# Inverse roots of 50 norms for each group of rows: nine VectorE steps, or one power on GpSimd in three pieces

## The chip, the cores and the metric

The kernel runs on all 8 cores of one Trainium2 chip. Each core computes 256 of the 2048 rows of the output and needs all 1024 rows of its batch for keys and values, so cores 0 to 3 work on the first batch and cores 4 to 7 on the second, with no exchange between them. The metric is the device time in microseconds of the slowest core. The engines are TensorE (PE), VectorE (DVE), ScalarE (ACT), GpSimd (POOL) and the DMA queue of SyncE (SP).

## The reference, cut to what matters

The computation is a transformer block in two halves. The first half is a layer norm, single-head causal attention over 1024 rows of 128 columns with only the 8 largest scores of a row kept, and a residual. The second half normalizes the result again, runs a 16-head causal attention with a root-mean-square norm on every head's query and key, and ends in a mixture of four small feed-forward networks. The norms that this case is about belong to the second attention:

```python
def _rms(x, w):
    return x * jax.lax.rsqrt(jnp.mean(x * x, axis=-1, keepdims=True) + EPS) * w
h = _rms(x, n1_w)                                  # x is the layer-normed input here
q = _rms(heads(wq), qn_w)                          # 16 heads of 8 columns: 16 norms a row
k = _rms(heads(wk), kn_w)
v = heads(wv)
...
ao = jnp.einsum('bhqk,bhkd->bhqd', attn, v)
```

## The kernel before, in words

The 1024 rows of a core's batch are 8 tiles of 128 rows, and two tiles make a group, so there are four groups (0 to 3). For each group there are 50 norms on each of the 128 partitions: 16 heads of keys of the first tile, 16 heads of keys of the second, 16 heads of the core's own queries, and 2 norms of the rows themselves. They stand in the tile `val[:, g, 0:50]`, and their inverse roots in `inv[:, g, 0:50]`.

The order of the whole program is written out by hand in the string SCHEDULE. Each word is an item (a kind and a number), every engine walks the same list and issues the items that are its own, in that order. So an engine's queue is first in, first out, and an item that waits holds everything behind it on its engine. The dictionary SIDE says for some kinds which engine takes which number.

The items around the change, for group g, in their order of dependence:

- `z` (VectorE, L786 to L794) computes mean and variance of the rows after the first attention, `zc` (L466) subtracts the mean (VectorE for groups 0, 1 and 3, GpSimd for group 2), `zT`, `kq` and `v` are the products on TensorE, `takez` (L649, L650) and `takekq` (L656, L657) the copies out of PSUM on ScalarE.
- `rms` (VectorE) has 11 steps for each group. Step 0 (L803) sums the squares by head, step 1 (L810) turns the sums into scaled means with the epsilon, and steps 2 to 10 are `inverse_root` (L446 to L459): a first guess by a shift and an integer subtraction and two polynomial corrections, nine small operations of 50 columns, each of which waits for the one before. The number is KAPPA times the norm, since the two corrections leave out a factor that the scale makes up for.
- `kn` (L475, L479) multiplies the heads by their inverse roots: group 0 on VectorE, groups 1 to 3 on GpSimd. `takeV` (L676, ScalarE) scales the values by the last two.
- `hi` (L661, ScalarE), `r1` (L485: GpSimd for groups 0, 2 and 3, VectorE for 1), `mid` (L664, ScalarE), `lo` (L490, L491: VectorE for group 0, GpSimd for the others), `moreh` and `more` (L498, L500, L826, L827) split the scaled heads into three bf16 parts, and `keyT`, `qT` (L1152, TensorE) transpose them. `takeK` and `takeQ` (L505, L515) copy these out.
- `m` (L1174, TensorE) and `mr` (L837, VectorE) find the largest score of each row and head from group 0 on; `most` (L850, L853) stores it.

Other VectorE work stands between the steps of `rms` in the list: `x1` (L774), `stats` (L778) and the thirteen steps of `y` (L861 to L873), which hold an inverse root of their own on 2 columns (tile `sn`). GpSimd's list before the change has only `select` (L584), `zc.2`, `kn`, `r1` and `lo` after its constants and two additions (L565 to L573). One matter of numbers: `rms.0` to `rms.10` of the list are the 11 steps of group 0, `rms.11` to `rms.21` those of group 1, and so on.

Of the kernel before, what the change touches and what calls it, by code (L numbers as in the profile page):

```python
# [166 lines left out]
r1.1 keyT.0@3 takeO.1 z.15 qT.0@4 moreh.1 mid.1 rms.22 zT.3@5 takeK.0 lo.1 takeQ.0 keyT.1@0 takez.3 rms.23 more.1 y.0 takeK.1 keyT.2@1 rms.24 y.1
rms.25 kq.3@3 y.2 rms.26 takeK.2 y.3 rms.27 y.4 keyT.3@0 rms.28 y.5 rms.29 y.6 takekq.3 v.3@4 rms.30 y.7 rms.31 y.8 qT.1@1 rms.32 y.9 takeK.3 kn.2
y.10 rms.33 m.0@6 y.11 rms.34 takeQ.1 y.12 rms.35 mr.0 hi.2 m.1@0 takeV.2 r1.2 rms.36 most.0 m.2@6 moreh.2 rms.37 most.1 mr.1 qT2.0@5 takeQ2.0 rms.38
mr.2 m.3@2 mid.2 lo.2 rms.39 more.2 m.4@0 rms.40 most.2 mr.3 qT.2@5 keyT.4@6 takeQ.2 rms.41 most.3 mr.4 keyT.5@7 qT2.1@2 takeQ2.1 rms.42 takeK.4 m.5@0  # L170
rms.43 takeK.5 s2.0@2 takeV.3 kn.3 most.4 mr.5 e2.0 s2.1@6 m.6@4 hi.3 most.5 s2.2@2 mr.6 e2.1 qT2.2@0 r1.3 v2.0@1 most.6 e2.2 takeQ2.2 m.7@4 most.7
mid.3 moreh.3 v2.1 s2.3@2 mr.7 lo.3 qT2.3@0 e2.3 m.8@6 takeQ2.3 more.3 v2.2 mr.8 m.9@2 qT.3@0 mr.9 keyT.6@4 keyT.7@5 takeK.6 takeQ.3 s2.4@2 takeK.7
v2.3 s2.5@6 e2.4 sums.0 m.10@4 most.8 most.9 e2.5 s2.6@0 mr.10 m.11@2 e2.6 back.0@6 v2.4@7 mr.11 m.12@0 s2.7@4 v2.5 inverse.0 mr.12 e2.7 m.13@2 v2.6
qT2.4@4 mr.13 v2.7 m.14@0 takeQ2.4 mr.14 m.15@4 most.10 heads.0 m.16@0 most.11 mr.15 qT2.5@6 takeQ2.5 mr.16 m.17@2 s2.8@4 sums.1 s2.9@0 e2.8 mr.17
m.18@6 e2.9 most.12 back.1@2 mr.18 v2.8@3 m.19@4 most.13 inverse.1 s2.10@0 heads.1 v2.9 mr.19 e2.10 qT2.6@2 m.20@6 takeQ2.6 s2.11@0 mr.20 v2.10 e2.11
m.21@4 aoT.0@2 s2.12@6 mr.21 takeA.0 s2.13@0 e2.12 v2.11 most.14 s2.14@4 most.15 e2.13 qT2.7@2 v2.12 takeQ2.7 e2.14 s2.15@0 v2.13 e2.15 s2.16@4
proj.0@2 e2.16 v2.14 x2.0 s2.17@0 v2.15 base.0 s2.18@6 e2.17 x2.1 v2.16@2 sums.2 s2.19@4 e2.18 x2.2 s2.20@0 x2.3 x2.4 e2.19 v2.17 x2.5 s2.21@6 x2.6
e2.20 v2.18 x2.7 x2.8 s2.22@4 e2.21 x2.9 v2.19 x2.10 e2.22 s2.23@0 x2.11 v2.20 x2.12 e2.23 v2.21 s2.24@4 back.2@3 e2.24 s2.25@0 inverse.2 v2.22 e2.25
heads.2 xfT.0@6 v2.23 v2.24 takeF.0 s2.26@0 s2.27@4 e2.26 v2.25 s2.28@6 e2.27 gate.0@3 s2.29@0 logits.0 v2.26 e2.28 logits.1 hb.0@3 logits.2 v2.27
e2.29 logits.3 v2.28 logits.4 act.0 logits.5 v2.29 logits.6 hb.1@0 win.0 hb.2@1 sums.3 hb.3@4 win.1 back.3@2 win.2 win.3 act.1 win.4 act.2 inverse.3  # L180
gtanh.0 hb.4@0 act.3 heads.3 hb.5@1 silu.0 act.4 weights.0 weights.1 aoT.1@2 hb.6@0 act.5 weights.2 hb.7@3 takeA.1 weights.3 act.6 hb.8@1 weights.4
act.7 weights.5 silu.1 proj.1@2 weights.6 act.8 hb.9@3 weights.7 x2.13 hb.10@0 weights.8 base.1 act.9 hb.11@1 x2.14 act.10 warm.0@2 weights.9 act.11
hb.12@3 x2.15 weights.10 hb.13@0 x2.16 glu.0 act.12 hb.14@1 x2.17 act.13 down.0@4 x2.18 glu.1 act.14 warm.1 x2.19 out.0 warm.2 warm.3 x2.20 warm.4
x2.21 x2.22 warm.5 x2.23 warm.6 x2.24 warm.7 x2.25 warm.8 down.1@3 xfT.1@0 down.2@1 out.1 takeF.1 down.3@2 out.2 gate.1@0 hb.15@3 out.3 hb.16@4
logits.7 act.15 hb.17@1 logits.8 act.16 hb.18@2 logits.9 act.17 hb.19@0 logits.10 act.18 logits.11 logits.12 hb.20@1 silu.2 act.19 logits.13 hb.21@3
win.5 gtanh.1 act.20 hb.22@0 win.6 act.21 win.7 hb.23@1 act.22 win.8 silu.3 hb.24@0 win.9 act.23 weights.11 weights.12 hb.25@2 act.24 weights.13
# [1126 lines left out]
```

## Time and profile before

| | us |
|---|---|
| median of 3 runs (lowest, highest) | 128.09 (126.55, 128.34) |
| the profiled execution | 128.27 |
| span of its slowest core, core 7 | 126.4 |
| spans of the eight cores | 123.1 to 126.4 |
| busy on core 7: PE, DVE, ACT, POOL | 108.9, 101.0, 76.8, 24.9 |

The span is the time from the first to the last instruction of a core; the profiled execution's own time holds 1.9 us more around it. Busy time is the sum over an engine's instructions, and an engine that is idle is waiting for another or for its own sequencer. All rows below are of core 7 unless a row names another.

### The profile page before, as it was taken

Reading aid. Unit: us, or ns where it says so; the run is one execution under the profiler, and the core shown is the slowest. Engines: PE = TensorE matmul, PEld = TensorE weight load, DVE = VectorE, ACT = ScalarE, POOL = GpSimd, SP = SyncE. Lnnn points to the kernel's source line nnn. Section 1 sums busy time; section 2 is a strip of 40 time slices with the busy share of each in tenths; the row PEclk is TensorE's granted clock in tenths of the full one; section 3 lists DMA queues with packets and bytes.
Section 4 is the critical chain, followed back from the end, with each engine's and each line's share of the span. In section 5 each row is a group of like instructions: output and inputs, shape, how many; then the busy total and the mean of one; then the engine's idle time right before and its main releaser. Section 6 shows DMA issues by size and latency. Waiting matters only on the chain.

```text
span 126.4 us, 3169 instructions; the slowest of 8 cores (123.1 to 126.4 us)
## 1 busy us (share of the span) xinstructions
PE 108.9 (86%) x1061; PEld 81.9 (65%) x1061; DVE 101.0 (80%) x378; ACT 76.8 (61%) x175; POOL 24.9 (20%) x51
## 2 busy tenths in 40 slices
PE   4239899999799979888856989988999999999991
PEld 4127464766799978787544556535465677999891
DVE  5359845999998999997999998989873823885883
ACT  4012366778778695778827838325677888861650
POOL 7301304047207334312232510000000000000000
PEclk9999999999999999968999999999999999999999
DMA  2898200000000000000000000000000000000000
GB/s 37 185 338 295 118 0 3 0 0 0 5 3 0 5 0 3 0 5 3 0 0 0 0 5 0 5 0 0 0 5 3 0 8 5 0 5 0 21 0 21
DMA packets 1439, 3.40 MB, mean 27 GB/s; under 512 B 144, under 2 KB 656, under 8 KB 1424
## 3 DMA queue, kind: packets, MB, share of 16 engines
q1 hardware_dynamic: 1136, 2.87, 7.4%
q10 hardware_dynamic: 288, 0.34, 1.3%
...
HBM read 3.08 MB, written 0.13 MB: 25 GB/s over the span
## 4 chain that ended last, share of the span: by engine, by line
PE 51%; DVE 31%; issue 7%; DMA 6%; ACT 3%; DVEq 0%
PE ps L1204 8%; PE ps L1194 7%; DVE mx L837 7%; PE ps L1241 6%; DMA w<-in_wts 6%; PE ps L1174 5%; PE ps L1022 4%; DVE m L749 3%; PE ps L1114 3%; PE ps L1152 3%; PE ps L1085 2%; DVE repl L756 2%; PE ps L1136 2%; PE ps L1220 2%; PE ps L1251 1%
## 5 line engine op out<-in xcount | busy, mean ns | idle before, releaser
L837 DVE TENSOR_REDUCE mx<-ps 128x1 f32<-128x768 f32 (+3 forms) x22 | 24.4, 1119 | 2.6 <-PE ps L1176 2.5
L688 ACT ACTIVATE pt<-ps 128x512 f32<-128x512 f32 (+3 forms) x30 | 19.4, 682 | 7.7 <-PE ps L1194 3.8
L1174 PE MATMUL ps<-kst,qst 128*128 128x512 bf16 (+1 forms) x48 | 13.3, 345 | 2.0 <-DVE mx L837 1.0
L1194 PE MATMUL ps<-qst,kst 128*128 128x128 bf16 (+3 forms) x120 | 13.8, 231 | 0.8 <-issue 0.4
L1204 PE MATMUL ps<-pt,vg 128*32 128x128 f32 (+3 forms) x240 | 13.2, 304 | 0.0
L1194 PEld LDWEIGHTS ps<-qst,kst 128*128 128x128 bf16 x120 | 9.3, 98 | 5.3 <-issue 1.9
L1114 PE MATMUL ps<-vo,pselT 128*128 128x128 f32 x72 | 9.6, 278 | 0.7 <-DVE xs L774 0.7
L584 POOL TENSOR_TENSOR psel<-prob,repl 128x512 f32<-128x512 f32 (+3 forms) x4 | 7.0, 1748 | 13.4 <-ACT prob L634 13.4
L1152 PE MATMUL ps<-identb,pad 128*128 128x128 bf16 x96 | 7.1, 229 | 2.5 <-DVE pad L827 2.5
L1114 PEld LDWEIGHTS ps<-vo,pselT 128*128 128x128 f32 x72 | 8.7, 192 | 0.9 <-DVE xs L774 0.8
L1101 PE MATMUL ps<-xT,qT 128*128 128x512 f32 (+3 forms) x24 | 9.2, 497 | 0.0
L1152 PEld LDWEIGHTS ps<-identb,pad 128*128 128x128 bf16 x96 | 6.2, 104 | 3.6 <-issue 3.5
L749 DVE MAX8 m<-ps 128x8 f32<-128x128 f32 (+7 forms) x8 | 6.1, 762 | 3.0 <-PE ps L1103 3.0
L1176 PE MATMUL ps<-cst,identb 128*128 128x256 bf16 x32 | 8.4, 272 | 0.0
L712 ACT ACTIVATE hid<-ps 128x128 f32<-128x128 f32 x22 | 5.7, 278 | 4.1 <-PE ps L1241 4.0
L1174 PEld LDWEIGHTS ps<-kst,qst 128*128 128x128 bf16 x48 | 3.6, 97 | 6.2 <-issue 3.0
L1196 PE MATMUL ps<-cst,identb 128*128 128x64 bf16 x64 | 7.4, 193 | 0.0
L1204 PEld LDWEIGHTS ps<-pt,vg 128*32 128x32 f32 x240 | 5.0, 108 | 3.3 <-issue 1.1
L525 ACT COPY qst<-ps 64x256 bf16<-64x256 bf16 x12 | 4.4, 364 | 3.8 <-PE ps L1160 3.7
L505 ACT COPY kst<-ps 128x1024 bf16<-128x1024 bf16 x5 | 5.1, 1012 | 2.5 <-PE ps L1152 2.5
L634 ACT ACTIVATE prob<-ps,negm 128x128 f32<-128x128 f32 (+7 forms) x8 | 5.8, 736 | 0.4 <-DVE repl L756 0.4
L756 DVE MATCH_REPLACE8 repl<-m,ps 128x128 f32<-128x128 f32 (+7 forms) x8 | 6.0, 748 | 0.0
...
## 6 DMA issues: line engine op xcount, KB each, us to landing
...
out<-xo SPq DMA_DIRECT2D x2, 64.0 KB, 1.6
...
```

Of the source, the lines that this page charges most:

```text
L688: nc.scalar.activation(pt[:, n % NPT, :, 0:wdt], two("s2", n, 2 * CH).rearrange("p (n q) -> p n q", n=4)[:, :, 0:wdt], ACT.Exp, scale=floa ...
L749: v.max(m8[:, n, :], two("scores", n, P * (n + 1))).then_inc(topped, 1)
L756: v.match_replace(out=repl[:, n % 2, 0:wdt], in_to_replace=m8[:, n, :], in_values=two("scores", n, wdt), imm_value=MARK).then_inc(chosen, 1)
L837: v.tensor_reduce(mx[:, g, p:p + np_], two("m", n, np_ * keys).rearrange("p (n k) -> p n k", n=np_), AX_X, ALU.max).then_inc(m_reduced, 1)
L1101: last = mm(bank[:, 0:wdt], qT[:, n * P:(n + 1) * P], xT[:, k0:k0 + wdt], start=True, stop=not diag)
L1114: last = mm(bank_of(what, n)[:, 0:D], pselT[:, n % 2, kb * P:(kb + 1) * P], vo[:, kb, :], start=(kb == 0), stop=(kb == n))
L1152: last = nc.tensor.transpose(bb[:, p * P:(p + 1) * P], pad[:, g, i, 2 * p:2 * p + 2, :].rearrange("p a c -> p (a c)"), identb[:])
L1174: last = mm(both[:, at:at + wdt], ql, kst[:, p + i, k0:k0 + wdt], start=True, stop=not diag)
L1176: last = mm(both[:, at + wdt - 2 * P:at + wdt], identb[:], mask_q, start=False, stop=True)
L1194: last = mm(bank[:, 0:wdt], kst[:, p, kb * P:(kb + 1) * P], ql, start=True, stop=not diag)
L1204: last = mm(bank[32 * i:32 * i + 32, c0:c0 + wdt], vg[:, kb, 4 * quad + i, :], pt[:, n % NPT, i, 0:wdt], start=first, stop=final)
L1241: last = mm(bank_of(what, n)[:, 0:P], wt, rr, start=(q == 0), stop=(q == nr - 1))
```

## The change

The nine steps of `inverse_root` are dropped for the 50 norms of each group, 36 VectorE instructions in all, and `rms` has 2 steps for each group instead of 11. A new item `unit` on GpSimd raises `val` to the power -0.5 in three instructions of 16, 16 and 18 columns (a `tensor_tensor` with a tile that holds -0.5), and both readers of `inv` wait for all three. KAPPA is dropped from the numbers that go into these norms. The inverse roots of `ln`, `y` and `x2` stay as they are. In SCHEDULE the steps `rms.2` to `rms.10` of each group are taken out, `unit.g` stands right behind the second step, and the rest keeps its order. A memset of the exponent tile is added to GpSimd's constants.

```diff
 LN = ROOT + 7
-RMS = ROOT + 2
+RMS = 2
+UNITS = ((0, H), (H, 2 * H), (2 * H, NV))
...
-x1.5 stats.5 zT.1@0 rms.0 takeT.6 z.8 rms.1 z.9 v.0@1 rms.2 takez.1 z.10 rms.3 own.0@2 z.11 rms.4 zc.2 rms.5 kq.1@0 rden.7 rms.6 takeO.0 rms.7 rms.8
-turn.7@2 takekq.1 rms.9 rms.10 kn.0 v.1@4 takeV.0 av.6@0 takeT.7 rms.11 rms.12 rms.13 hi.0 rms.14 rms.15 moreh.0 zT.2@1 r1.0 rms.16 x1.6 rms.17
-stats.6 av.7@0 rms.18 rms.19 mid.0 rms.20 rms.21 takez.2 lo.0 kn.1 takeV.1 more.0 kq.2@1 x1.7 stats.7 v.2@2 hi.1 z.12 own.1@0 takekq.2 z.13 zc.3 z.14
+x1.5 stats.5 zT.1@0 rms.0 takeT.6 z.8 rms.1 unit.0 z.9 v.0@1 takez.1 z.10 own.0@2 z.11 zc.2 kq.1@0 rden.7 takeO.0 turn.7@2 takekq.1 kn.0 v.1@4 takeV.0
+av.6@0 takeT.7 rms.2 rms.3 unit.1 hi.0 moreh.0 zT.2@1 r1.0 x1.6 stats.6 av.7@0 mid.0 takez.2 lo.0 kn.1 takeV.1 more.0 kq.2@1 x1.7 stats.7 v.2@2 hi.1
...
         def scale_heads(eng, g):
-            eng.wait_ge(rms_step, RMS * (g + 1))
+            eng.wait_ge(unit_ready, len(UNITS) * (g + 1))
...
+            pool.memset(minus_half[:], -0.5).then_inc(half_ready, 1)
...
+            pool.wait_ge(half_ready, 1)
             for what, n in ORDER:
+                if what == "unit":
+                    pool.wait_ge(rms_step, RMS * (n + 1))
+                    for a, b in UNITS:
+                        pool.tensor_tensor(inv[:, n, a:b], val[:, n, a:b], minus_half[:, a:b], ALU.pow).then_inc(unit_ready, 1)
...
                 elif what == "takeV":
-                    act.wait_ge(rms_step, RMS * (n + 1))
+                    act.wait_ge(unit_ready, len(UNITS) * (n + 1))
...
                     if i == 1:
-                        ins = v.tensor_scalar(ua[:, bt], mv[:, bt, 1], LN_EPS, KAPPA * RMS_EPS, ALU.add, ALU.mult)
+                        ins = v.tensor_scalar(ua[:, bt], mv[:, bt, 1], LN_EPS, RMS_EPS, ALU.add, ALU.mult)
                     if i == 2:
-                        ins = v.scalar_tensor_tensor(out=val[:, g, 3 * H:NV], in0=mv[:, bt, 1], scalar=KAPPA, in1=ua[:, bt], op0=ALU.mult, op1=ALU.add)
+                        ins = v.tensor_tensor(val[:, g, 3 * H:NV], mv[:, bt, 1], ua[:, bt], ALU.add)
...
-                        ins = v.scalar_tensor_tensor(out=three, in0=three, scalar=KAPPA / HD, in1=epsu[:, g].unsqueeze(2).to_broadcast([P, 3, H]),
+                        ins = v.scalar_tensor_tensor(out=three, in0=three, scalar=1.0 / HD, in1=epsu[:, g].unsqueeze(2).to_broadcast([P, 3, H]),
                                                      op0=ALU.mult, op1=ALU.add)
-                    if i >= 2:
-                        ins = inverse_root(v, i - 2, inv[:, g], val[:, g], scr[:])
                     ins.then_inc(rms_step, 1)
```

## Rows read from the trace of the kernel before

**Rows 1.** The page's 40 slices of the span: VectorE's busy share in tenths.
```profile
DVE  5359845999998999997999998989873823885883
```

**Rows 2.** Busy time by stretch: length, then each engine's busy us, clock, DMA share.
```profile
40.00:50.00 10.00, 9.29 (x86) 8.76 (x84) 9.47 (x36) 7.21 (x20) 4.59 (x6) 1.00 0.01 2
59.00:76.00 17.00, 13.28 (x155) 8.58 (x153) 16.34 (x38) 10.72 (x26) 5.30 (x8) 1.00 0.00 1
```

**Rows 3.** The chain that ended last, in order of time: start, us, what.
```profile
41.14 0.21 DVE inv L446
...
60.73 0.73 DVE inv L448
```

**Rows 4.** VectorE in order of time, groups 0 and 1: start, us, instruction.
```profile
40.05 0.98 DVE L810 SCALAR_TENSOR_TENSOR val<-val,epsu 128x48 f32<-128x48 f32 x1
...
43.46 0.56 DVE L475 TENSOR_TENSOR kq<-kq,inv 128x384 f32<-128x384 f32 x1
44.06 0.29 DVE L479 TENSOR_TENSOR kq<-kq,nqk 128x128 f32<-128x128 f32 x1
...
44.84 0.21 DVE L810 SCALAR_TENSOR_TENSOR val<-val,epsu 128x48 f32<-128x48 f32 x1
...
45.78 0.81 DVE L452 TENSOR_TENSOR scr<-scr,val 128x50 f32<-128x50 f32 x1
...
47.94 0.42 DVE L490 TENSOR_TENSOR pad<-kq,pad 128x256 bf16<-128x256 f32 x1
...
49.65 0.34 DVE L774 SCALAR_TENSOR_TENSOR xs<-ps,rden,xs 128x128 f32<-128x128 f32 x1
```

**Rows 5.** GpSimd in order of time, the work around groups 0 and 1.
```profile
38.60 2.36 POOL L584 TENSOR_TENSOR psel<-prob,repl 128x1024 f32<-128x1024 f32 x1 [6.14 <-ACT prob L634]
40.95 1.18 POOL L466 TENSOR_SCALAR tmp<-xs,mv 128x128 f32<-128x128 f32 x2
45.54 0.98 POOL L485 TENSOR_TENSOR kq<-kq,pad 128x384 f32<-128x384 f32 x1 [3.41 <-ACT pad L661]
48.10 0.97 POOL L475 TENSOR_TENSOR kq<-kq,inv 128x384 f32<-128x384 f32 x1 [1.59 <-DVE inv L459]
```

**Rows 6.** GpSimd's instructions by line and shape: busy us, mean ns, idle before.
```profile
L565 POOL TENSOR_TENSOR nqk<-head_in 128x8 f32<-128x8 f32 x1 | 0.2, 203 | 4.5 <-DMA head_in<-in_head 4.5
L568 POOL TENSOR_TENSOR bvo<-bvo,head_in 128x128 f32<-128x128 f32 x1 | 0.4, 407 | 3.2 <-ACT bvo L615 3.2
```

**Rows 7.** ScalarE in order of time, from the copy of `kq` to `mid.0`.
```profile
42.72 0.47 ACT L657 COPY kq<-ps 128x384 f32<-128x384 f32 x1
43.51 0.63 ACT L676 ACTIVATE vg<-ps,inv 128x128 f32<-128x128 f32 x2 [0.32 <-issue]
...
44.92 0.53 ACT L661 CAST pad<-kq 128x384 bf16<-128x384 f32 x1
...
46.55 0.51 ACT L664 CAST pad<-kq 128x384 bf16<-128x384 f32 x1
```

**Rows 8.** VectorE in order of time, groups 2 and 3.
```profile
56.54 0.84 DVE L458 SCALAR_TENSOR_TENSOR sn<-sn 128x2 f32<-128x2 f32 x1
...
59.59 1.23 DVE L837 TENSOR_REDUCE mx<-ps 128x4 f32<-128x1024 f32 x1 [0.78 <-PE ps L1176]
...
62.84 0.20 DVE L452 TENSOR_TENSOR scr<-scr,val 128x50 f32<-128x50 f32 x1
62.95 1.22 DVE L837 TENSOR_REDUCE mx<-ps 128x2 f32<-128x1024 f32 x1
```

**Rows 9.** PE on core 7 in one 2-us stretch: length, busy, clock, DMA.
```profile
56.00:58.00 2.00, 2.00 (x15) 0.50 0.01 4
```

**Rows 10.** Span and mean granted TensorE clock of two cores of different batches.
```profile
core 2: 125.2 us, clock 0.996
...
core 7: 126.4 us, clock 0.986
```

**Rows 11.** The page's DMA issues, the smallest: KB each, us to landing.
```profile
out<-xo SPq DMA_DIRECT2D x2, 64.0 KB, 1.6
```

More of the change, by code:

```diff
@@ L167 @@
[L167 to L186, printed above, removed]
@@ L187 @@
-hb.26@1 weights.14 act.25 hb.27@3 weights.15 act.26 hb.28@0 weights.16 act.27 down.4@2 glu.2 act.28 down.5@1 weights.17 glu.3 hb.29@0 weights.18
-down.6@3 weights.19 act.29 weights.20 weights.21 down.7@0 out.4 out.5 out.6 out.7
+x1.5 stats.5 zT.1@0 rms.0 takeT.6 z.8 rms.1 unit.0 z.9 v.0@1 takez.1 z.10 own.0@2 z.11 zc.2 kq.1@0 rden.7 takeO.0 turn.7@2 takekq.1 kn.0 v.1@4 takeV.0
+av.6@0 takeT.7 rms.2 rms.3 unit.1 hi.0 moreh.0 zT.2@1 r1.0 x1.6 stats.6 av.7@0 mid.0 takez.2 lo.0 kn.1 takeV.1 more.0 kq.2@1 x1.7 stats.7 v.2@2 hi.1
@@ new lines @@
+z.12 own.1@0 takekq.2 z.13 zc.3 z.14 r1.1 keyT.0@3 takeO.1 z.15 qT.0@4 moreh.1 mid.1 rms.4 zT.3@5 takeK.0 lo.1 takeQ.0 keyT.1@0 takez.3 rms.5 unit.2
+more.1 y.0 takeK.1 keyT.2@1 y.1 kq.3@3 y.2 takeK.2 y.3 y.4 keyT.3@0 y.5 y.6 takekq.3 v.3@4 y.7 y.8 qT.1@1 y.9 takeK.3 kn.2 y.10 rms.6 m.0@6 y.11 rms.7
+unit.3 takeQ.1 y.12 mr.0 hi.2 m.1@0 takeV.2 r1.2 most.0 m.2@6 moreh.2 most.1 mr.1 qT2.0@5 takeQ2.0 mr.2 m.3@2 mid.2 lo.2 more.2 m.4@0 most.2 mr.3
+qT.2@5 keyT.4@6 takeQ.2 most.3 mr.4 keyT.5@7 qT2.1@2 takeQ2.1 takeK.4 m.5@0 takeK.5 s2.0@2 takeV.3 kn.3 most.4 mr.5 e2.0 s2.1@6 m.6@4 hi.3 most.5
@@ new lines @@
+s2.2@2 mr.6 e2.1 qT2.2@0 r1.3 v2.0@1 most.6 e2.2 takeQ2.2 m.7@4 most.7 mid.3 moreh.3 v2.1 s2.3@2 mr.7 lo.3 qT2.3@0 e2.3 m.8@6 takeQ2.3 more.3 v2.2
+mr.8 m.9@2 qT.3@0 mr.9 keyT.6@4 keyT.7@5 takeK.6 takeQ.3 s2.4@2 takeK.7 v2.3 s2.5@6 e2.4 sums.0 m.10@4 most.8 most.9 e2.5 s2.6@0 mr.10 m.11@2 e2.6
+back.0@6 v2.4@7 mr.11 m.12@0 s2.7@4 v2.5 inverse.0 mr.12 e2.7 m.13@2 v2.6 qT2.4@4 mr.13 v2.7 m.14@0 takeQ2.4 mr.14 m.15@4 most.10 heads.0 m.16@0
+most.11 mr.15 qT2.5@6 takeQ2.5 mr.16 m.17@2 s2.8@4 sums.1 s2.9@0 e2.8 mr.17 m.18@6 e2.9 most.12 back.1@2 mr.18 v2.8@3 m.19@4 most.13 inverse.1 s2.10@0
@@ new lines @@
+heads.1 v2.9 mr.19 e2.10 qT2.6@2 m.20@6 takeQ2.6 s2.11@0 mr.20 v2.10 e2.11 m.21@4 aoT.0@2 s2.12@6 mr.21 takeA.0 s2.13@0 e2.12 v2.11 most.14 s2.14@4
+most.15 e2.13 qT2.7@2 v2.12 takeQ2.7 e2.14 s2.15@0 v2.13 e2.15 s2.16@4 proj.0@2 e2.16 v2.14 x2.0 s2.17@0 v2.15 base.0 s2.18@6 e2.17 x2.1 v2.16@2
+sums.2 s2.19@4 e2.18 x2.2 s2.20@0 x2.3 x2.4 e2.19 v2.17 x2.5 s2.21@6 x2.6 e2.20 v2.18 x2.7 x2.8 s2.22@4 e2.21 x2.9 v2.19 x2.10 e2.22 s2.23@0 x2.11
+v2.20 x2.12 e2.23 v2.21 s2.24@4 back.2@3 e2.24 s2.25@0 inverse.2 v2.22 e2.25 heads.2 xfT.0@6 v2.23 v2.24 takeF.0 s2.26@0 s2.27@4 e2.26 v2.25 s2.28@6
@@ new lines @@
+e2.27 gate.0@3 s2.29@0 logits.0 v2.26 e2.28 logits.1 hb.0@3 logits.2 v2.27 e2.29 logits.3 v2.28 logits.4 act.0 logits.5 v2.29 logits.6 hb.1@0 win.0
+hb.2@1 sums.3 hb.3@4 win.1 back.3@2 win.2 win.3 act.1 win.4 act.2 inverse.3 gtanh.0 hb.4@0 act.3 heads.3 hb.5@1 silu.0 act.4 weights.0 weights.1
+aoT.1@2 hb.6@0 act.5 weights.2 hb.7@3 takeA.1 weights.3 act.6 hb.8@1 weights.4 act.7 weights.5 silu.1 proj.1@2 weights.6 act.8 hb.9@3 weights.7 x2.13
+hb.10@0 weights.8 base.1 act.9 hb.11@1 x2.14 act.10 warm.0@2 weights.9 act.11 hb.12@3 x2.15 weights.10 hb.13@0 x2.16 glu.0 act.12 hb.14@1 x2.17 act.13
@@ new lines @@
+down.0@4 x2.18 glu.1 act.14 warm.1 x2.19 out.0 warm.2 warm.3 x2.20 warm.4 x2.21 x2.22 warm.5 x2.23 warm.6 x2.24 warm.7 x2.25 warm.8 down.1@3 xfT.1@0
+down.2@1 out.1 takeF.1 down.3@2 out.2 gate.1@0 hb.15@3 out.3 hb.16@4 logits.7 act.15 hb.17@1 logits.8 act.16 hb.18@2 logits.9 act.17 hb.19@0 logits.10
+act.18 logits.11 logits.12 hb.20@1 silu.2 act.19 logits.13 hb.21@3 win.5 gtanh.1 act.20 hb.22@0 win.6 act.21 win.7 hb.23@1 act.22 win.8 silu.3 hb.24@0
+win.9 act.23 weights.11 weights.12 hb.25@2 act.24 weights.13 hb.26@1 weights.14 act.25 hb.27@3 weights.15 act.26 hb.28@0 weights.16 act.27 down.4@2
@@ L189 @@
+glu.2 act.28 down.5@1 weights.17 glu.3 hb.29@0 weights.18 down.6@3 weights.19 act.29 weights.20 weights.21 down.7@0 out.4 out.5 out.6 out.7
 """
@@ L285, in build @@
         inv = sb("inv", [P, NG, NV])
-        scr = sb("scr", [P, NV])
+        minus_half = sb("minus_half", [P, NV])
         pad = sb("pad", [P, NG, 3, H, SLOT], BF16)
@@ L372, in build @@
         rms_step = sem("rms_step")
+        half_ready = sem("half_ready")
+        unit_ready = sem("unit_ready")
         hi_ready = sem("hi_ready")
```

## The prediction

> **What bounds the kernel now.** I read the slices of the page first, then the busy time by stretch, then the chain of waits, and last each engine's instructions in order of time. The slices show VectorE at nine tenths almost without a break from the sixth slice to the 27th, the stretch in which all four groups of norms are worked [rows 1]. The stretches say it in time: of the 10 us from 40 to 50, VectorE is busy for 9.47 and GpSimd for 4.59, and of the 17 us from 59 to 76 it is 16.34 and 5.30 [rows 2]. The chain runs over the root steps themselves, from the first step of group 0 at 41.14 to a step of group 3 at 60.73 [rows 3]. So what is taken from VectorE in these stretches is worth its time, if what replaces it isn't longer. One more thing is to be seen before costing anything: GpSimd's work makes VectorE longer. L810 on 48 columns takes 0.98 us at 40.05 and 0.21 at 44.84 [rows 4]; the first ends at 41.03, and GpSimd's `select` ends at 40.96 [rows 5]. L452 takes 0.81 at 45.78, with GpSimd's L485 running from 45.54 to 46.52. A VectorE operation with two operands in SBUF stands still until the GpSimd instruction under way ends; the reductions from PSUM (L837, 1.22 and 1.23) show nothing of it [rows 8].
>
> **What is removed, and what it was worth.** In group 0 the nine steps fill, with three steps of `z` and a reciprocal between them, the 2.43 us from the end of L810 (40.05 + 0.98 = 41.03) to `kn.0` at 43.46 [rows 4]. In group 1 they stand between L810's end (44.84 + 0.21 = 45.05) and `lo.0` at 47.94, 2.89 us that hold `x1.6` and `stats.6` too. In group 2 they alternate with the steps of `y`, which is itself a chain of dependent steps and goes on without them. It ends ahead of an idle of 0.78 us before the first `mr` at 59.59 [rows 8], so I give that group nothing. In group 3 the steps stand between long reductions and cost their distance to the next one: L452 at 62.84, L837 at 62.95, so 0.11 us. Eight of them fall into the saturated stretch, 8 x 0.11 = 0.9, and one with some waiting of its own makes it **1.0 us gained**. The 0.73 of L448 at 60.73 [rows 3] is mostly such a standstill, and I don't count it: `most.0`, next in the list, is there to take it over.
>
> **What is added.** Three powers for a group, together U. No row shows a power. From below: an elementwise instruction of 8 columns takes 0.203 us, of 128 columns 0.407 [rows 6], of 1024 columns 2.36 [rows 5], so (2.36 - 0.407) / 896 = 2.2 ns a column and 0.13 fixed. Three pieces of a plain operation would then be 3 x 0.13 + 50 x 0.0022 = 0.5 us. From above: a power is a logarithm, a product and an exponential. I take that as twice the nine steps of the root, 18 steps. Were each a whole instruction of 0.2, U would be 3 x 18 x 0.2 = 10.8 us. Between these ends I take 18 steps inside one instruction, each at the price a column has in the rows: 3 x 0.13 + 50 x 18 x 0.0022 = **2.4 us**. It is an estimate; the 18 is my choice, and everything below hangs on it.
>
> The Trainium skill, GPSIMD Engine Reference, section 7, says that a chain of dependent fp32 operations costs 4 cycles an element for each link. At the clock of its section 1 (1.2 GHz) the same 18 steps would be 60 ns a column, an estimate of U = 3.4 us, and the time by it would be 131.2. No run here shows it.
>
> **The path, step by step, with U = 2.4.** GpSimd starts 0.09 us behind the result it waits for: `hi.0` ends at 44.92 + 0.53 = 45.45 [rows 7] and `r1.0` starts at 45.54 [rows 5]. So `unit.0` runs from 41.1 to 43.5. Nothing of VectorE's list hides it beyond three small steps, since `kn.0` stands in front of all else and waits. At 43.5 two things are released at once: `kn.0` on VectorE, and `zc.2`, two instructions of 1.18 us together, which stood at 40.95 before [rows 5] and is queued behind `unit.0` now. By the standstill above, `kn.0` is held for about half of that to all of it, and ends near 45.3 instead of 44.06 + 0.29 = 44.35. The two `rms` steps of group 1 follow with the 0.70 they needed before (44.35 to 45.05) and end at 46.0. `unit.1` takes GpSimd from 46.1 to 48.5, and there it is ahead of `r1.0`, whose input is ready long before, at 45.45. `r1.0` runs to 49.5 instead of 46.52, `mid.0` on ScalarE to 50.1 instead of 47.06. `lo.0` on VectorE, which before waited not for `mid.0` but for the last root steps and started at 47.94, starts at 50.2. It is held by `kn.1` as before (that one started at 48.10, into the middle of `lo.0`, [rows 5]), so `x1.7` moves from 49.65 [rows 4] by about 2.2 us, and with it the rest: group 1's split, group 3's input and the first `m`. Both powers lie one behind the other on this path, so **each us of U costs about 2**. `unit.2` and `unit.3` are covered: by the `y` steps and the idle 0.78, and by the reductions of `mr`; if that cover were gone, each would cost U. `unit.2` can hold the two-operand steps of `y`, as L458 on 2 columns took 0.84 at 56.54 [rows 8]; the same idle takes it. The extra memset and the scalar changes of `z` cost nothing: GpSimd waits 4.5 us for its first input [rows 6], and the number of instructions is the same.
>
> **Sum.** 128.27 (the profiled execution) + 2.2 - 1.0 = 129.4. That execution is 0.2 above the median of the runs, so 129.2 against 128.09: slower by 0.9%, which is no more than a measurement of this kernel can tell, as I take 2% (2.6 us, so 125.5 to 130.7) for that.
>
> **Rival 1, a cheap power.** With U = 1, `unit.0` ends at 42.1, `zc.2` at 43.3, and `kn.0` is done before `kq.1` is there (copied at 42.72 + 0.47 = 43.19, [rows 7]). From here ScalarE leads: its 0.32 of idle before the values goes, `hi.0` ends at 45.2, `r1.0` behind `unit.1` (44.1 to 45.1) ends at 46.2, and `lo.0` starts at about 46.85, 1.1 earlier, with 0.3 less of standstill. Gain 1.4 + 1.0 = 2.4, time 125.9, against the median 125.7. A still shorter power gives hardly more, since ScalarE sets the pace. But core 7 has something else to lose: from 56 to 58 its granted clock is 0.50, the 1.2 GHz level, while TensorE had been idle in pieces before [rows 9], and it is 1.2 us longer than core 2, whose clock average is higher [rows 10]. Both halves of the gain together would give 124.5. The balance between gain and loss is at U = 1.9. For it: GpSimd is busy for under half the stretch. Against it: a price under 1 us needs a power that costs little more than an addition.
>
> **Rival 2, a dear power: `unit.0` and `unit.1` in series take over the path.** The mechanism is the one above, its place is `kn.0` and `r1.0`, its price 2 us for each us of U over 2.4. It decides from U = 3.1, where 129.2 + 1.4 passes 130.7. U = 3.6 gives 131.6, U = 4.5 gives 133.4, the upper end of 10.8 would give 146. For it: `r1.0` is already late on this path and stands directly behind the power. Also, a larger gap in front of TensorE could let more cores fall to the lower clock, which on core 7 costs the 1.2 us.
>
> **Rival 3, the first power is a special one.** If something must be fetched before the first power, `unit.0` alone is longer. The shortest fetch in the page is 1.6 us from issue to landing [rows 11]. It lies on the path once: 129.2 + 1.6 = 130.8. Against it: the first elementwise instruction of GpSimd took only 0.203 [rows 6]. The Trainium skill, GPSIMD Engine Reference, section 2.1, gives about 6 us for the first call of a freshly loaded kernel on GpSimd; by that the time would be 135.2. The row of the first addition doesn't show such a cost.
>
> **How the numbers follow.** Forecast (U from 1.6 to 3.1, its own range 127.6 to 130.6): 0.38. Rival 1 (U under 1.6): 0.28, of which 0.22 passes 2%, because the clock's 1.2 us is likely to go with it in part. Rival 2: 0.28. Rival 3: 0.06. So faster 0.22, within 2% 0.38 + 0.06 = 0.44, slower 0.34. The time is the forecast's, 129.2. The range reaches into rival 1 with both halves of its gain nearly full (124.7) and into rival 2 up to U = 4.5 (133.4), and leaves out the dearest powers, about 1 in 10, and a little below.
>
> **What would show it.** The rows of the three powers give U at once; everything else follows from whether it is above or below 1.9. Right: `kn.0` starts within 0.3 us of 43.5, `zc.2` and `kn.0` start together with a long L475, `r1.0` starts directly at the end of `unit.1`, near 48.5, and the first `mr` of group 0 moves from 59.59 to about 61.8, while the stretch from it to the end of group 3's split is 1 us shorter. Wrong: a `unit` that ends before `kq.1` is copied (then ScalarE bounds the stretch), VectorE reductions that lengthen under a power, or a first `mr` that doesn't follow `x1.7`, which would mean that the path between them has slack that I took for none. If the slowest core is no longer core 7, or its clock stays full, 1.2 us of the difference belong to the clock and not to the steps.

## The result, and the profile after

The changed kernel takes 154.78 us (median of 4 runs, 154.53 to 155.09), the kernel before 128.13 in its 4 runs (126.55 to 128.34). The ratio is 1.214, with a 95% interval of 1.2074 to 1.2206: **slower by 21%**, or by 26.7 us. The forecast was 129.2 and its range ended at 133.4. The slowest core of the profiled execution is core 7 again, with a span of 152.8 us instead of 126.4, so the two traces can be laid side by side.

The slices of the page and the shares of the chain come first. The slice of the 40 is 3.8 us long here.

```profile
DVE  6288479998600500867920067998998754288683
POOL 7104023530999999339999980410000000000000
PEclk9999999999996559569965555999999999999999
...
PE 43%; POOL 25%; DVE 14%; issue 7%; DMA 4%; ACT 4%; DVEq 0%; ACTq 0%; POOLq 0%
```

VectorE, which stood at nine tenths almost without a break [rows 1], now has slices of 0 where GpSimd has its nines, and GpSimd holds a quarter of the chain. The groups by line and shape give the price that the prediction had no row for (behind the count: busy us, mean ns of one, idle before).

```profile
L582 POOL TENSOR_TENSOR inv<-val,minus_half 128x16 f32<-128x16 f32 x8 | 23.1, 2904 | 1.5 <-DVE val L817 1.2
L582 POOL TENSOR_TENSOR inv<-val,minus_half 128x18 f32<-128x18 f32 x4 | 12.8, 3212 | 0.0
```

A power on 16 columns takes 2.90 us, on 18 columns 3.21. Three pieces are **U = 8.97 us**, where the prediction took 2.4. The chain that ended last shows that this isn't hidden anywhere. It holds all four groups' powers (start, us, what):

```profile
40.65 8.98 POOL inv L582 x3
...
51.32 0.37 POOL inv L582
51.69 2.52 issue
54.21 6.07 POOL inv L582 x2
...
68.48 8.96 POOL inv L582 x3
77.52 0.86 POOL kq L476
78.45 0.45 POOL kq L480
78.90 8.88 POOL inv L582 x3
87.78 0.87 POOL kq L486
```

What VectorE does meanwhile is told by four of its instructions (start, us, instruction; in brackets the idle time before it and what ended it):

```profile
49.65 0.56 DVE L476 TENSOR_TENSOR kq<-kq,inv 128x384 f32<-128x384 f32 x1 [8.49 <-POOL inv L582]
...
61.73 0.51 DVE L491 TENSOR_TENSOR pad<-kq,pad 128x256 bf16<-128x256 f32 x1 [9.90 <-ACT pad L671]
...
70.15 0.16 DVE L453 TENSOR_TENSOR sn<-sn 128x2 f32<-128x2 f32 x1
...
89.23 0.23 DVE L831 COPY pad<-pad 128x256 bf16<-128x256 bf16 x1 [12.01 <-ACT pad L671]
```

The first is `kn.0`, behind `unit.0`. The second is `lo.0`: it names ScalarE's `mid.0`, which waits for `r1.0`, which is queued behind `unit.1` on GpSimd. The fourth is `more.2`, which waits in the same way through `mid.2` and `r1.2` for `unit.3`, 12.01 us. The third, a step of `y` in the middle of `unit.2` (68.48 to 77.44), has two operands in SBUF and its ordinary 0.16 us; of that more below.

The two halves of the loss can be read from one line of each trace, the 22 reductions `mr` (minimum, median and maximum ns, first and last start). The first is the kernel before on core 7, the second the changed one.

```profile
L837 DVE TENSOR_REDUCE mx<-ps x22: 944/1210/1225, 59.6 to 93.6; 128x1 f32<-128x768 f32 x8, 128x1 f32<-128x1024 f32 x8, 128x2 f32<-128x1024 f32 x4, 128x4 f32<-128x1024 f32 x2
```
```profile
L842 DVE TENSOR_REDUCE mx<-ps x22: 944/1211/1225, 73.1 to 120.0; 128x1 f32<-128x768 f32 x8, 128x1 f32<-128x1024 f32 x8, 128x2 f32<-128x1024 f32 x4, 128x4 f32<-128x1024 f32 x2
```

The first reduction comes 13.5 us later, the stretch from first to last takes 46.9 instead of 34.0, 12.9 more, and from the last one to the end it is 32.8 in both. 13.5 + 12.9 = 26.4, the whole difference of the spans. By the chain the first half is due to groups 0 and 1 and the second to groups 2 and 3; that is a reading of one trace so far, and the experiments test it.

### The profile page after: what moved, and what is told of

Read it like the earlier page. It is cut to its first block, busy times and chain, and to the rows that moved or that the text cites. A ratio compares the mean times of both kernels' runs of the same rounds, so it can differ in the third digit from the quotient of the medians.

```text
span 152.8 us, 3140 instructions; the slowest of 8 cores (150.3 to 152.8 us)
## 1 busy us (share of the span) xinstructions
PE 114.7 (75%) x1055; PEld 87.2 (57%) x1061; DVE 94.8 (62%) x342; ACT 76.4 (50%) x175; POOL 60.9 (40%) x64
## 4 chain that ended last, share of the span: by engine, by line
PE 43%; POOL 25%; DVE 14%; issue 7%; DMA 4%; ACT 4%; DVEq 0%; ACTq 0%; POOLq 0%
POOL inv L582 22%; PE ps L1209 7%; PE ps L1199 6%; PE ps L1246 5%; DMA w<-in_wts 4%; PE ps L1179 4%; PE ps L1027 3%; DVE m L756 3%; DVE mx L842 2%; PE ps L1090 2%; PE ps L1157 2%; PE ps L1119 2%; PE ps L1141 1%; DVE repl L763 1%; PE ps L1181 1%
## 5 line engine op out<-in xcount | busy, mean ns | idle before, releaser
L582 POOL TENSOR_TENSOR inv<-val,minus_half 128x16 f32<-128x16 f32 (+1 forms) x12 | 35.8, 3007 | 1.4 <-DVE val L817 1.2
L1157 PE MATMUL ps<-identb,pad 128*128 128x128 bf16 x96 | 8.5, 257 | 7.8 <-POOL pad L492 7.2
L1209 PE MATMUL ps<-pt,vg 128*32 128x128 f32 (+3 forms) x240 | 13.2, 304 | 0.0
L1157 PEld LDWEIGHTS ps<-identb,pad 128*128 128x128 bf16 x96 | 7.4, 118 | 9.3 <-issue 9.1
L1119 PE MATMUL ps<-vo,pselT 128*128 128x128 f32 x72 | 11.3, 311 | 0.0
L1181 PE MATMUL ps<-cst,identb 128*128 128x256 bf16 x32 | 9.7, 309 | 1.9 <-ACT qst L516 1.7
L1027 PE MATMUL ps<-ident,tmp 128*128 128x128 f32 x16 | 4.7, 376 | 7.8 <-POOL tmp L467 6.7
L1119 PEld LDWEIGHTS ps<-vo,pselT 128*128 128x128 f32 x72 | 10.3, 223 | 0.1
L671 ACT CAST pad<-kq 128x384 bf16<-128x384 f32 x4 | 2.1, 515 | 15.4 <-POOL kq L486 15.4
L1141 PE MATMUL ps<-w,zTs 128*128 128x128 f32 x24 | 4.3, 324 | 5.2 <-ACT epsu L657 5.2
L1027 PEld LDWEIGHTS ps<-ident,tmp 128*128 128x128 f32 x16 | 2.4, 169 | 9.5 <-issue 7.7
```

The costliest lines, as they stand in the source:

```text
L582: pool.tensor_tensor(inv[:, n, a:b], val[:, n, a:b], minus_half[:, a:b], ALU.pow).then_inc(unit_ready, 1)
L1027: return nc.tensor.transpose(dst, src, ident[:])
L1119: last = mm(bank_of(what, n)[:, 0:D], pselT[:, n % 2, kb * P:(kb + 1) * P], vo[:, kb, :], start=(kb == 0), stop=(kb == n))
L1157: last = nc.tensor.transpose(bb[:, p * P:(p + 1) * P], pad[:, g, i, 2 * p:2 * p + 2, :].rearrange("p a c -> p (a c)"), identb[:])
L1181: last = mm(both[:, at + wdt - 2 * P:at + wdt], identb[:], mask_q, start=False, stop=True)
L1209: last = mm(bank[32 * i:32 * i + 32, c0:c0 + wdt], vg[:, kb, 4 * quad + i, :], pt[:, n % NPT, i, 0:wdt], start=first, stop=final)
```

## The experiments

**Theory S**: the price of the power is the whole cause. All four powers lie in series on the path, each with its 8.97 us less what slack its place has. **Rivals**: the new order or the hand-overs between engines cost something themselves; a power holds VectorE's operations; groups 2 and 3 are covered, as the prediction had it; TensorE's lower clock in the gaps is a good part of it. In all variants the readers of `inv` wait for what writes it, as in the two kernels. The variants are one program with switches, and the diffs below are shortened to what they change in effect. The four kernels marked "one run" have no interval. The table gives, beside the time, the median over the eight cores of the first `mr` and of the stretch from the first to the last one.

| kernel | us | before, same chip | first `mr` | to the last `mr` |
|---|---|---|---|---|
| before | 128.13 | | 57.9 | 33.7 |
| the change | 154.78 | 128.13 | 71.9 | 46.9 |
| before, and powers and products at the end of GpSimd's list (one run) | 130.99 | 127.6 | 57.9 | 33.9 |
| plain products instead of powers | 125.75 | 127.6 | 55.5 | 34.3 |
| same, and a memset of 1.8 us ahead | 131.59 | 127.6 | 61.5 | 33.9 |
| same, and a power of 8 columns ahead | 127.44 | 127.7 | 57.3 | 34.1 |
| one power of 50 columns | 152.96 | 127.6 | 70.9 | 46.0 |
| power for groups 0, 1 (one run) | 142.45 | 127.08 | 72.7 | 33.8 |
| power for groups 2, 3 (one run) | 140.28 | 127.08 | 57.2 | 47.4 |
| power for group 3 (one run) | 134.35 | 127.08 | 58.0 | 41.1 |
| group 3's root on GpSimd in plain steps | 127.41 | 127.08 | 57.5 | 33.6 |
| the change, TensorE given more than its gaps hold | 164.10 | 127.7 | 74.7 | 54.0 |
| the change, TensorE kept busy | 153.68 | 127.89 | 72.3 | 45.1 |

From the start of the last `mr` to the end the median is 32.8 us in every kernel of the table but the third, where it is 34.5. So the two columns hold the other differences, up to which core is the slowest.

### What a power costs

```diff
+            pool.tensor_tensor(bout[:, at:at + cols], val[:, 0, 0:cols], bexp[:, 0:cols], ALU.pow)   # 1, 8, 16, 50 columns, and others
```

> The kernel before, with a row of instructions added at the end of GpSimd's list, where GpSimd is idle from about 73 us on: powers on 1, 8, 16 and 50 columns of the norms to -0.5, 16 columns of a constant 1.7 to -0.5, 16 columns of the norms to 2.0, products on 16 and 50 columns, a scalar product on 50, and three products of 1024 columns. Nothing reads their results. In the changed kernel 16 columns took 2.90 us and 18 took 3.21, so 154 ns a column and 0.44 fixed. Theory A (a software routine per column, whatever the numbers): 1 column 0.6, 8 columns 1.7, 16 columns 2.9, 50 columns 8.1 us, and the constant and the exponent 2.0 take the same 2.9. Theory B (the cost is in the numbers): the constant or the exponent 2.0 is shorter by over 0.3 us. Products: 16 columns 0.2, 50 columns 0.25. The time stays that of before, 128, as the work stands off the path. While the powers run (about 21 us) VectorE operations with two operands in SBUF keep their length if a power doesn't hold them, and are longer by whole powers if it does; while the three wide products run they are longer by up to 2.4 us.

GpSimd by line and shape, where the names tell the operands (`bsrc` holds 1.7, `btwo` 2.0, `bexp` -0.5); then the line of the tile that `bexp` powers and products write, with minimum, median and maximum ns:

```profile
L648 POOL TENSOR_TENSOR bout<-val,btwo 128x16 f32<-128x16 f32 x1 | 2.9, 2902 | 0.0
L648 POOL TENSOR_TENSOR bout<-bsrc,bexp 128x16 f32<-128x16 f32 x1 | 2.9, 2900 | 0.0
...
L648 POOL TENSOR_TENSOR bout<-val,bexp 128x8 f32<-128x8 f32 x1 | 1.7, 1651 | 0.0
...
L648 POOL TENSOR_TENSOR bout<-val,bexp 128x1 f32<-128x1 f32 x1 | 0.6, 579 | 0.1
...
L648 POOL TENSOR_TENSOR bout<-val,bexp x6: 223/1115/8335, 73.1 to 92.3; 128x16 f32<-128x16 f32 x2, 128x50 f32<-128x50 f32 x2, 128x1 f32<-128x1 f32 x1, 128x8 f32<-128x8 f32 x1
```

1 column takes 0.58 us, 8 take 1.65, 16 take 2.90, 50 take 8.34. That is 0.42 us and **0.158 us a column** (from 1 to 50: 7.76 / 49), and neither a constant base (2.900) nor another exponent (2.902) is more than 4 ns from the norms' own 2.904 in the changed kernel: theory A, and theory B falls. The shortest of the six, 0.223, is the product of 16 columns. The single run was 130.99 us instead of the expected 128. Two VectorE rows of core 2, the slowest, show where half of the 3.4 us went:

```profile
84.87 0.18 DVE L914 SCALAR_TENSOR_TENSOR pad<-mx,pad 128x8 bf16<-128x8 f32 x1
...
94.90 1.82 DVE L914 SCALAR_TENSOR_TENSOR pad<-mx,pad 128x8 bf16<-128x8 f32 x1
```

The first lies beside the power of 50 columns (78.1 to 86.4), the second beside the wide products (from 92.93): a standstill of 1.6 us, and the end behind the last `mr` is 1.7 us longer in the median of the cores, 34.5 instead of 32.8. On core 2 it is 35.9; there the granted clock was 0.57 from 98 to 102, where core 0 kept 1.00. In both TensorE had been busy for only 2.5 of the 4 us before; why one fell and the other didn't is open.

### A plain product in its place

```diff
-    pool.tensor_tensor(inv[:, n, a:b], val[:, n, a:b], minus_half[:, a:b], ALU.pow)
+    pool.tensor_tensor(inv[:, n, a:b], val[:, n, a:b], minus_half[:, a:b], ALU.mult)
```

> The changed kernel with a product in place of the power in the same three instructions (so the inverse roots are left out and the numbers after them are others). My model of the path (nothing but U counts) with U = 0.5: 125.7, and 124.5 if the slowest core keeps its clock. The rival (the order of the changed kernel, or the cross-engine hand-overs, cost something themselves, and the power is not the whole of the 26 us): 128 or more.

125.75 us, ratio 0.9839 (0.9769 to 0.991). The same list, the same semaphores, the same three instructions (the inverse roots are left out), and the kernel is 1.9 us faster than the one before on that chip. That is under the 2% that the prediction asks of a change, but slower it isn't. So whatever the order and the hand-overs cost is less than the removed steps gave, and the rival (128 or more) falls: everything between 125.75 and 154.78 comes with the operation. Part of the 1.9 us can be TensorE's clock, since no core of this execution shows less than 0.999 and core 7 of the kernel before had 0.986 [rows 10]; the medians over the cores in the table depend less on it. GpSimd and VectorE of its slowest core, core 5:

```profile
41.20 0.58 POOL L601 TENSOR_TENSOR inv<-val,minus_half 128x16 f32<-128x16 f32 x3
41.76 1.25 POOL L478 TENSOR_SCALAR tmp<-xs,mv 128x128 f32<-128x128 f32 x2
44.20 0.57 POOL L601 TENSOR_TENSOR inv<-val,minus_half 128x16 f32<-128x16 f32 x3 [1.20 <-DVE val L850]
45.21 0.92 POOL L502 TENSOR_TENSOR kq<-kq,pad 128x384 f32<-128x384 f32 x1 [0.44 <-ACT pad L700]
...
41.87 0.66 DVE L492 TENSOR_TENSOR kq<-kq,inv 128x384 f32<-128x384 f32 x1 [0.16 <-POOL inv L601]
...
58.29 0.63 DVE L890 TENSOR_SCALAR pad<-mx 128x8 bf16<-128x8 f32 x1
...
62.10 0.88 DVE L890 TENSOR_SCALAR pad<-mx 128x8 bf16<-128x8 f32 x1
```

U is 0.58 us. `kn.0` follows after 0.16 us of idle and takes 0.66 with `zc.2` beside it: the hold by `zc.2` that the prediction priced at 0.6 to 1.2 us is 0.1. `r1.0` waits for ScalarE and no longer for GpSimd, as rival 1 said. The total met rival 1's 125.7, but not by its terms. The first `mr` is 2.4 us earlier, where 1.4 was expected, and the reductions that should be 1.0 shorter are 0.6 longer: the steps of group 3 are gone, but L890 (`most.0` and `most.2`) now takes 0.63 and 0.88 beside GpSimd's `r1.2` (57.97 to 58.88) and `kn.3` (62.08 to 62.93). The same two in the kernel before, core 7:

```profile
61.38 0.17 DVE L850 TENSOR_SCALAR pad<-mx 128x8 bf16<-128x8 f32 x1
...
65.01 0.17 DVE L850 TENSOR_SCALAR pad<-mx 128x8 bf16<-128x8 f32 x1
```

### The forecast's own U, with two kinds of delay

```diff
+    pool.memset(slow[:, 0:2048], 0.0)            # first of the two kernels
+    pool.tensor_tensor(slow[:, 16 * n:16 * n + 8], val[:, n, 0:8], minus_half[:, 0:8], ALU.pow)   # second
     for a, b in UNITS:
         pool.tensor_tensor(inv[:, n, a:b], val[:, n, a:b], minus_half[:, a:b], ALU.mult)
```

> As the one before, with a memset of 2048 columns in front of the three products of each group, which makes U about 2.2 us and reads nothing. It tests the forecast's own sum at the U that it assumed. Forecast's model (two units on the path, 2 us for each us of U, and 1.0 back): 128.8. Rival that the changed trace suggests (all four units lie in series on the path, one behind the other on GpSimd and through what waits for it): the slope from the run before is near 4, so the time is 4 x 1.7 = 6.8 us above it, near 132.5.

> The run with plain products, with one power of 8 columns into a tile that nobody reads in front of each group's three products (1.65 us, so U = 2.2 as in the run with the memset), to have the delay without what the memset does to VectorE (a tensor_scalar of 1.58 us and a copy of 1.88 beside it). Theory H (a power holds no VectorE operation, a memset does): every group costs 1.65 less its slack, which the run with plain products shows as 0.4 for unit.0 (ScalarE's copy), 0.4 for unit.1, over 1.65 for unit.2 and 0.7 for unit.3, so about 3.4 us over 125.75 at most: 128.5 to 129.2, which is also what the forecast's sum gives at that U (128.8). Rival (the memset's holds are not what made the other run long, the delay itself is): 131.6 as there.

With the memset the time is 131.59, ratio 1.0312 (1.0219 to 1.0405); with the power of 8 columns, which delays as much to within 0.2 us, it is 127.44, ratio 0.9967 (0.994 to 0.9993). One U of 2.2 to 2.4, two times 4 us apart. The first one is spoilt as a test of a delay, and its trace tells why (core 2, GpSimd and then VectorE):

```profile
40.94 1.81 POOL L599 MEMSET slow<- 128x2048 f32 x1
...
54.26 1.82 POOL L599 MEMSET slow<- 128x2048 f32 x1 [0.33 <-DVE val L850]
...
41.19 1.58 DVE L833 TENSOR_SCALAR epsu<-val 128x2 f32<-128x2 f32 x1
...
54.25 1.88 DVE L867 COPY pad<-pad 128x128 bf16<-128x128 bf16 x1
...
60.52 2.09 DVE L913 TENSOR_SCALAR ys<-xo,mo,sn 128x128 f32<-128x128 f32 x2
```

A tensor_scalar on 2 columns that takes 0.17 us elsewhere took 1.58 and ended with the memset; the copy likewise (0.19 elsewhere), and the last step of `y`, right ahead of the first `mr`, took 2.09 instead of 0.60 beside a memset from 60.67 to 62.47. Beside the power of 8 columns (40.97 to 42.62 in the other kernel, core 0) the same tensor_scalar took its ordinary time:

```profile
41.22 0.17 DVE L833 TENSOR_SCALAR epsu<-val 128x2 f32<-128x2 f32 x1
```

So theory H holds in kind: the memset holds VectorE, the power doesn't. In size it was too dear: 1.65 us of delay in each group cost 1.7 us in all, not 2.8 to 3.4, and nearly all of it at the first `mr` (55.5 to 57.3). Groups 2 and 3 cost nothing at this U (34.3 to 34.1).

### One piece instead of three

```diff
-UNITS = ((0, H), (H, 2 * H), (2 * H, NV))
+UNITS = ((0, NV),)
```

> The changed kernel with one power of 50 columns instead of three of 16, 16 and 18. Theory A (fixed cost of 0.44 us each, four units in series): 2 x 0.44 x 4 = 3.5 us shorter, 151.3. Rival (the pieces let VectorE work in between, and one long power holds it): the same or longer than 154.8.

152.96 us, ratio 1.1977 (1.1881 to 1.2072) against 1.214 for the change: 1.6% of 128 is 2.1 us, though the two intervals lie end to end. The expected 3.5 us were too many. The instruction takes 8.36 us where the three took 8.97, so 0.61 less, where two fixed costs of 0.42 would have made it 0.84: the price isn't quite a straight line. Four times 0.61 is 2.4, and the first `mr` and the stretch behind it are 1.0 and 0.9 us shorter. The rival falls: three pieces gained nothing for VectorE, they cost.

### Which groups pay

```diff
-MODES = "RRRR"     # nine VectorE steps in every group
+MODES = "PPRR"     # the power in groups 0 and 1; in two more kernels "RRPP" and "RRRP"
```

> The power for groups 0 and 1 only, the nine VectorE steps kept for groups 2 and 3. Theory S (a group's power lies on the path with what is left of it over its slack): from the run with plain products (groups 0 and 1 had 1.4 us of its gain) each of the two costs 8.97 - 0.58 = 8.4 us, so 127.6 - 1.4 + 16.8 = 143.0, and 1 us more if TensorE's clock falls in the gaps. The record's price of 2 us for each us of U gives the same here; so this run tells only whether the first two alone explain the 26.7 us of the changed kernel: if the time is 154, the other two are covered as the prediction said.

> The power for groups 2 and 3 only. The prediction's claim (both covered by the steps of y, the 0.78 us of idle and the reductions): 127.6 or a little less. Theory S: kn.2 starts at 53.8 + 8.95 + 0.1 = 62.8 instead of 56.5, unit.3 follows it on GpSimd from 64.2 to 73.1, and r1.2 behind that starts 12.7 us later than at 60.5; with about 1 us saved on VectorE the time is near 139.5.

> The power for group 3 only, directly behind the second rms step as in the changed kernel. The prediction's claim (covered by the reductions): 127. Theory S: unit.3 runs from 58.3 to 67.2, r1.2 stands behind it on GpSimd and starts 6.8 us later than at 60.5; less 1 to 2 us of slack and saved VectorE time, 132.5 to 133.5.

Single runs of 142.45, 140.28 and 134.35 us against 127.08: 15.4, 13.2 and 7.3 us. All three meet theory S (143.0, 139.5, 132.5 to 133.5) to within 0.9 us, and the claim that groups 2 and 3 are covered misses by 13. Put together, 142.45 + 140.28 - 127.08 = 155.7 us, 0.9 above the change: the groups' losses add up to the whole. The columns of the table separate them: groups 0 and 1 move the first `mr` by 14.8 us and leave the reductions alone, groups 2 and 3 leave the first `mr` alone and lengthen the stretch by 13.7, of which group 3 by itself makes 7.4 and group 2 the other 6.3 (by difference; no kernel has the power in group 2 alone). GpSimd of the kernel with the power for groups 2 and 3 (core 1):

```profile
53.54 9.01 POOL L602 TENSOR_TENSOR inv<-val,minus_half 128x16 f32<-128x16 f32 x3 [0.36 <-DVE val L851]
62.68 0.85 POOL L493 TENSOR_TENSOR kq<-kq,inv 128x384 f32<-128x384 f32 x1
...
64.02 8.93 POOL L602 TENSOR_TENSOR inv<-val,minus_half 128x16 f32<-128x16 f32 x3
72.91 0.91 POOL L503 TENSOR_TENSOR kq<-kq,pad 128x384 f32<-128x384 f32 x1
```

`unit.3` isn't hidden behind reductions: it is queued between `kn.2` and `r1.2` on GpSimd, and `r1.2` is what the next reductions wait for in the end (`more.2` at 89.23 in the trace of the change, 12.01 us idle).

### How much of it is TensorE's clock

```diff
+    for _ in range(FILL[n]):      # ahead of zT.2, kq.2, m.3 and qT.2; FILL = 45, 42, 35, 55, then 24, 22, 18, 28
+        mm(bank_of("fill", n)[:, 0:P], ident[:], ident[:], start=True, stop=True)
```

> The changed kernel, with 45, 42, 35 and 55 extra matmuls (the identity by itself, into a bank that nobody reads) in TensorE's list ahead of zT.2, kq.2, m.3 and qT.2, which are the items at which it stands still for 6.7, 5.2, 4.5 and 7.2 us. Theory K (part of the 26.7 us is TensorE at a granted clock of 0.5, the 1.2 GHz level, after these gaps): the clock of the stretch from 38 to 90 rises from 0.72 towards 1.0, the transposes L1157 x24 at 90.5 take 1.5 us instead of 2.7, the products behind the second gap 1.9 instead of 3.1, and the time is 2.5 to 3 us shorter, near 152. Rival (TensorE is off the path there, the powers alone set it): 154.8, or longer if the extra matmuls run past the gaps.

> The run before this one overran the gaps: a matmul of 128 columns in fp32 shows as two records and took 0.227 us, so the 45 of the first gap took 10.2 us and pushed zT.2 from 51.4 to 55.3. Here 24, 22, 18 and 28 extra matmuls, 5.4, 5.0, 4.1 and 6.4 us at the full clock, for gaps of 6.7, 5.2, 4.5 and 7.2 us. Theory K as before (TensorE at the 1.2 GHz level costs part of the 26.7 us): clock near 1.0 from 38 to 90, L1157 x24 in 1.5 us instead of 2.7, time 2.5 to 3 us below 154.8, near 152. Rival: 154.8, TensorE's clock is not on the path.

The first overran the gaps (its 2 x 45 records in the first gap took 10.2 us), and its 164.1 us, ratio 1.2818 (1.2748 to 1.2888), decide nothing. The second gave 153.68, ratio 1.2035 (1.1955 to 1.2115), 1.3 us below the change's ratio, with overlapping intervals. The traces are clearer. TensorE in two stretches of the changed kernel (length, busy, clock), and its transposes behind the fourth gap:

```profile
62.00:66.00 4.00, 3.62 (x25) 0.50 0.00 0
...
86.00:90.00 4.00, 0.00 (x0) 0.50 0.00 0
...
90.50 2.72 PE L1157 MATMUL ps<-identb,pad 128*128 128x128 bf16 x24 [7.16 <-POOL pad L492]
```

and with TensorE kept busy (core 4), the same transposes and the products behind the second gap:

```profile
90.77 1.50 PE L1193 MATMUL ps<-identb,pad 128*128 128x128 bf16 x24 [0.85 <-POOL pad L509]
...
62.58 1.62 PE L1177 MATMUL ps<-w,zTs 128*128 128x128 f32 x6 [3.50 <-ACT epsu L690]
```

Over 38 to 90 the granted clock is 0.93 instead of 0.72, the transposes take 1.50 instead of 2.72, and by the medians the stretch of the reductions is 1.8 us shorter while the first `mr` comes 0.4 later. Behind the second gap TensorE was idle for 3.5 us even so, the clock from 62 to 66 was 0.50, the 1.2 GHz level, and the products took 1.62 us as in the change. So the clock is a consequence that adds some 1 to 2 us to the 26.7 (what the slow products behind the second gap cost was not removed), less than the 2.5 to 3 that theory K said; the powers themselves are the rest.

### Can the gain be had without the power?

```diff
+    # group 3: the first two root steps stay on VectorE, the other seven run right behind lo.2 as ten plain GpSimd instructions
+    ops = [lambda: tt(q, y, y), lambda: tt(q, q, va), lambda: pool.tensor_scalar(q, q, -STEP_A, None, ALU.add), lambda: tt(y, q, y), ...]
```

> The kernel before, but for group 3 the last seven of the nine root steps run as ten plain products and sums of 50 columns on GpSimd, right behind lo.2, where GpSimd is idle from 64.8 to 68.5. Theory V (VectorE bounds this stretch and a step costs it 0.11 us): 7 x 0.11 = 0.8 us less, 126.8, as GpSimd needs about 10 x 0.3 = 3 us and kn.3 starts no later than 68.5. Rival (the GpSimd instructions hold VectorE operations, as L485 and L490 do, and kn.3 comes later): 127.6 or more.

127.41 us, ratio 1.0022 (0.9985 to 1.0058): the same. GpSimd's ten instructions took 3.5 us and `kn.3` started at 67.3, no later than before. But the stretch of the reductions is 0.15 us shorter instead of 0.8. VectorE in that stretch, core 7:

```profile
62.88 0.52 DVE L867 COPY pad<-pad 128x256 bf16<-128x256 bf16 x1
63.32 0.43 DVE L868 COPY pad<-pad 128x128 bf16<-128x128 bf16 x1
63.67 0.30 DVE L891 TENSOR_SCALAR pad<-mx 128x8 bf16<-128x8 f32 x1
...
67.41 0.78 DVE L891 TENSOR_SCALAR pad<-mx 128x8 bf16<-128x8 f32 x1
```

The two copies took 0.22 and 0.19 without a neighbour at 73.13 in the same trace, and L891 took 0.17 at 70.17. Here `lo.2`, the root and `kn.3` lie beside them. In the kernel before the same four (two `more` copies, `most.2`, `most.4`) took 0.48, 0.18, 0.17 (65.01) and 0.45 (68.99); the first two of them:

```profile
64.39 0.48 DVE L826 COPY pad<-pad 128x256 bf16<-128x256 bf16 x1
64.79 0.18 DVE L827 COPY pad<-pad 128x128 bf16<-128x128 bf16 x1
```

That is 0.75 us more in these four, nearly the 0.8 that the removed steps were to give: standstills beside GpSimd's work took it back. Of the variants that compute the inverse roots, none beat the kernel before.

## Why the prediction was wrong

- **What bounds the kernel** held for the stretch up to the first `mr`: with U at 0.58, VectorE's removed steps were worth 2.4 us there, the prediction had 1.4. (The slices stand at nine tenths from the eighth on, not from the sixth; nothing hangs on it.)
- **The price of the power is the step that failed.** "18 steps inside one instruction, each at the price a column has in the rows" gave 39 ns a column and U = 2.4; measured are 158 ns a column and U = 8.97. With everything else as predicted, that alone moves its time from 129.2 to 142.3. The price that the clause took for a step, 2.2 ns a column, is that of a product, and no row bore out that a step of a power costs the same, nor the 18; at that price the power would be 72 steps. The estimate by the Trainium skill's GPSIMD Engine Reference (section 7) with the same 18 steps was 60 ns a column, nearer but short by a factor of 2.6. The upper end of 10.8 us stood in the working, with 146 us to go with it, and the range stopped at U = 4.5: with both ends that far apart and the row nearest to the low one a different operation, the high end belonged in the range.
- **The place of `unit.0` and `unit.1`** was right: `kn.0` 8.49 us idle, `r1.0` directly at the end of `unit.1`, both in series. The slope of 2 was right only above U = 2.2: from the kernel with the power of 8 columns to the change the first `mr` moves by 14.6 us (57.3 to 71.9) for 6.8 us of U. Between 0.58 and 2.2 it is 1.0 (125.75 to 127.44), since there the path still had slack, 0.44 us of it where `r1.0` waits for ScalarE. And `kn.0` wasn't held by `zc.2`: it took 0.56 us at 49.65, as before, and `zc.2` beside it 1.58 instead of 1.18.
- **"`unit.2` and `unit.3` are covered"** failed at this U, and that is the second half of the miss (12.4 us). The cover of `unit.2` was said to be the steps of `y`; the path runs through `kn.2`, which is queued behind it on GpSimd, and has 2.7 us of slack (8.97 less the 6.3 that it cost). `unit.3` was said to lie beside the reductions; it stands ahead of `r1.2` in GpSimd's queue, and had 1.6 us (8.97 less 7.4). The prediction named what lies beside each power, and not what is queued behind it on its own engine. At its own U of 2.4 the claim was right: in the kernel with a power of 8 columns neither cost anything.
- **"1.0 us gained" in the reductions** failed. The stretch was 0.6 us longer without the steps and with plain products, and 0.15 shorter with the root on GpSimd. The 0.11 us was the distance to the next instruction; but the next ones then stood beside GpSimd's work. The prediction had said this of one step only, L448, whose standstill `most.0` would take over, and so it did (0.63 us).
- **"By the standstill above"**: a power doesn't hold VectorE. The rows of before showed plain GpSimd instructions holding it, and it was carried over to the power unseen. It was also drawn too narrow: L890 and the copies of `more` have one operand and were held too.
- **Rival 2**, the dear power in series, named the mechanism for groups 0 and 1, with 0.28. By its slope of 2, U = 8.97 would have been 142.3, and the kernel with the power in these two alone took 142.45; the missing 12.4 us are groups 2 and 3 (13.2 in their experiment).
- **Rival 3**, a special first power, didn't occur: the first three took 8.97 us and the second 8.96. (The row that it took for a fetch, `out<-xo`, is a store of results.) The Trainium skill, GPSIMD Engine Reference, section 2.1, gives about 6 us for the first call of a freshly loaded kernel; no such time appears in the trace.

Would the forecast have been right at its own U? At U = 2.2 the time is 127.44, where its sum gives 128.8. The verdict, no measurable change (ratio 0.9967), would have stood, but in part by luck: the slope that was too steep at this U and the 1.0 us of gain that wasn't there partly cancel.
